# Adding the residual of an attention item on GpSimd instead of TensorE

**Profile.** One profiled execution on the slowest core, in us unless ns is written; L12 is line 12 of the kernel. 1 busy time (PEld: TensorE's weight loads), 2 busy tenths in 40 slices (PEclk: granted clock), 3 DMA queues, 4 the chain that ended last, 5 costly groups with the idle time before them and its releaser, 6 DMA issues. The chain is left out here.

```text
span 730.0 us, 15878 instructions
## 1 busy us (share of the span) xinstructions
PE 544.7 (75%) x5293; PEld 447.7 (61%) x5294; DVE 490.8 (67%) x1317; ACT 367.0 (50%) x926; POOL 390.5 (53%) x496
## 2 busy tenths in 40 slices
PE   1795899837999953379998266999704899972795
PEld 1685898824777742257776254888602677762695
DVE  4975666659998797599886560555455998965132
ACT  2352655424888620268885032655403788840363
POOL 5714233357786410588753773466616887537143
PEclk9887899965999985579999578999955899995698
DMA  4195000079950000993000112222130000012231
GB/s 140 39 335 178 1 1 0 1 121 173 172 93 2 2 0 0 214 237 74 2 2 1 42 52 55 70 77 76 37 115 0 2 17 2 29 32 100 68 98 35
DMA packets 58021, 49.20 MB, mean 67 GB/s; under 512 B 5256, under 2 KB 52046, under 8 KB 57947
## 3 DMA queue, kind: packets, MB, share of 16 engines
q1 hardware_dynamic: 53262, 39.81, 24.8%
q0 software_dynamic: 3872, 7.40, 3.0%
q10 hardware_dynamic: 816, 1.07, 0.5%
HBM read 20.19 MB, written 28.13 MB: 66 GB/s over the span
## 5 line engine op out<-in xcount | busy, mean ns | idle before, releaser
L906 POOL TENSOR_TENSOR at_exps<-at_exps,at_rtotal 128x1232 f32<-128x1232 f32 x48 | 107.9, 2247 | 59.0 <-DVE at_rtotal L962 59.0
L975 ACT ACTIVATE at_pT<-banks 77x512 f32<-77x512 f32 x192 | 103.6, 590 | 20.9 <-PE banks L1025 20.9
L1025 PE MATMUL banks<-ident,at_exps 128*77 128x128 f32 x768 | 104.8, 281 | 0.4
L1025 PEld LDWEIGHTS banks<-ident,at_exps 128*77 128x77 f32 x768 | 89.1, 152 | 10.1 <-issue 10.1
L948 DVE TENSOR_REDUCE at_mx<-banks 128x16 f32<-128x1232 f32 x48 | 67.7, 1410 | 23.0 <-PE banks L1057 22.8
L954 DVE TENSOR_TENSOR at_exps<-banks,at_mx 128x616 f32<-128x616 f32 x96 | 72.2, 794 | 12.5 <-PE banks L1025 11.8
L961 DVE TENSOR_REDUCE at_total<-at_exps 128x16 f32<-128x1232 f32 x48 | 68.4, 1425 | 1.6 <-ACT at_exps L996 1.6
L1054 PE MATMUL banks<-at_k_wide,at_qT 32*128 32x308 f32 x384 | 46.3, 556 | 28.5 <-DVE at_exps L954 26.4
L996 ACT ACTIVATE at_exps<-at_exps 128x616 f32<-128x616 f32 x96 | 64.0, 709 | 6.2 <-DVE at_exps L954 6.0
L1579 POOL DMA_INDIRECT gf_y_rows<-gf_y,gf_target x46 | 45.2, 983 | 40.3 <-DVE gf_y L1699 27.1
L1032 PE MATMUL banks<-at_pT,at_v_wide 77*32 77x128 f32 x1536 | 62.1, 280 | 0.0
(11 more groups left out here) (397 smaller groups left out, 1358.5 us busy)
## 6 DMA issues: line engine op xcount, KB each, us to landing
gf_scratch<-blank SPq DMA_DIRECT2D x19, 520.0 KB, 12.5
sf_scratch<-blank SPq DMA_DIRECT2D x9, 1028.0 KB, 18.1
gf_rows<-gf_scratch SPq DMA_DIRECT2D x23, 130.0 KB, 2.2
sf_rows<-sf_scratch SPq DMA_DIRECT2D x19, 128.5 KB, 2.1
raw_L_W<-in_L_ffn_W SPq DMA_DIRECT2D x1, 2048.0 KB, 9.6
L_W<-in_L_ffn_W SPq DMA_DIRECT2D x2, 1024.0 KB, 13.2
at_exps<-gf_y_rows SPq DMA_DIRECT2D x4, 512.0 KB, 5.6
L_We<-in_L_ffn_We SPq DMA_DIRECT2D x1, 1024.0 KB, 6.4
```

What stands on the lines that cost most here:

```text
L906: p_.tensor_tensor(e[:, :, :], e[:, :, :], spread(rtotal[n % 2][:, :], 2, S), ALU.mult).then_inc(probs_ready, 1)
L975: s.activation(pT[:, Q4 * k:Q4 * k + Q4, :], b_pT[k % 2][0:S, :], ACT.Copy).then_inc(pT_ready, 1)
L1025: last = m_.transpose(b_pT[k % 2][0:S, T * i:T * i + T], exps[n % EB][:, Q4 * k + i, :], r.ident[:, :])
```

**Old kernel.**

| what | value |
|---|---|
| median of 3 runs | 729.03 us (728.95 to 732.57) |
| the profiled execution | 731.63 us, span 730.0 us, mean granted TensorE clock 0.854 |
| PE matmul | 544.7 us, 75% of the span |
| PE weight load | 447.7 us, 61% |
| VectorE | 490.8 us, 67% |
| ScalarE | 367.0 us, 50% |
| GpSimd | 390.5 us, 53% |

**Computes.**

```python
def cond(q, k, v, tau, delta, Wq, bq, Wk, bk, Wv, bv, Wo, bo):   # layers 1, 2, 3
    qh, kh, vh = heads(q @ Wq.T + bq), heads(k @ Wk.T + bk), heads(v @ Wv.T + bv)
    scores = einsum('blhe,bshe->bhls', qh, kh) * tau + delta
    a = softmax(scores / sqrt(E), axis=-1)
    return einsum('bhls,bshd->blhd', a, vh).reshape(B, L, D) @ Wo.T + bo

x = x + cond1(layernorm(x), ctx, ctx, tau, delta, ...)
x = x + quantized_linear(layernorm(x))
x = x + cond2(...);  x = x + gated_ffn(layernorm(x))
x = x + cond3(...);  x = x + switch_ffn(layernorm(x))
```

**Patch.** The product of `x` with the identity is left out of the front bank. ScalarE evicts the item's output into one of two new buffers `upd`, and GpSimd adds `upd` to `x` in SBUF, at the step of the eviction, behind its other work on attention items but ahead of the normalisation of item t+5. Those who read the final `x` wait for GpSimd's add instead of ScalarE's eviction.

```diff
+        upd = several(2, "upd", [T, D])
...
         def x_final(engine, n):
 
-            engine.wait_ge(front_taken, fronts(n + 5))
+            engine.wait_ge(x_added, n + 1)
...
                         p_.tensor_copy(blocks[:, :, :, 0:DH], v_nat[:, n, :].rearrange("s (g j e) -> s g j e", g=4, j=4)).then_inc(v_wide_ready, 1)
+                    n = t - 5
+                    if valid(n):
+                        pool.wait_ge(front_taken, fronts(t))
+                        p_.tensor_tensor(r.x[:, n, :], upd[n % 2][:, :], r.x[:, n, :], ALU.add).then_inc(x_added, 1)
                     n = t + 5
                     if valid(n):
                         i, k = n // G, n % G
...
                     if valid(n):
-                        last = s.activation(r.x[:, n, :], b_front[:, YY], ACT.Copy)
+                        after(act, x_added, n - 1)
+                        last = s.activation(upd[n % 2][:, :], b_front[:, YY], ACT.Copy)
...
-                            m_.matmul(b_front[:, YY], r.ones3[:, :], bias("bo"), start=False, stop=False, skip_group_check=True)
-                            last = m_.matmul(b_front[:, YY], r.ident[:, :], r.x[:, n, :], start=False, stop=True, skip_group_check=True)
+                            last = m_.matmul(b_front[:, YY], r.ones3[:, :], bias("bo"), start=False, stop=True, skip_group_check=True)
```

More of the change, by code:

```diff
@@ L857, in attention @@
         order_s = sem("dve_order")
-        zeroed = sem("zeroed")
+        zeroed, x_added = sem("zeroed"), sem("x_added")
+        upd = several(2, "upd", [T, D])
         xn_ready, front_psum, front_taken = sem("xn_ready"), sem("front_psum"), sem("front_taken")
```

**Estimate beforehand.** TensorE was taken to set the pace in the three attentions, about 4.9 us per item. +8.9 - 4 us in the first and -3 to -3.5 us in each other gave about -2 us: 727 us, range 721 to 733.

**After the run.** Run time stayed within half a per cent, up by 0.49%.

The changed kernel takes 732.25 us (median of 12 runs, 730.33 to 736.9) against 728.99 us for the kernel before (727.69 to 732.57). The ratio is 1.0049, with a 95% interval of 1.0031 to 1.0067: slower by 2.3 to 4.9 us. The forecast was 727 us.

A forecast was written before the change was run, and what follows sets the result against it.

The forecast's parts named there:

- order: Start of the quantized layer: GpSimd's deviations wait behind the adds of steps 17 to 20, starting 8.9 us later.
- the sum: Whole kernel: +8.9 - 4 us in the first attention, -3 to -3.5 us in each other, about -2 us.
- The loss in the first attention: Into the quantized layer: deviations wait for the last eviction and add, to 256.2 in the old time, 8.9 us later.
- The saving per item: TensorE in the three attentions: without the identity product each item shortens by about 0.22 to 0.28 us.
- The number of items that gain: Each attention: of 16 items, 12 to 16 steps gain, giving 3 to 4 us per attention, 9 to 12 us in all.
- The adds cost next to nothing: Behind the second and third attention: first deviations come inside step 17, ahead of the adds, so next to nothing is lost.

**Why the prediction was wrong.**

The main cause of the slower time is order; the forecast had its price right, and the sum came out with the wrong sign because the adds cost some 5 us beside it, which the forecast put at next to nothing. The deviations of the quantized layer, which start VectorE's work there, stand behind GpSimd's adds of the last items, so VectorE normalised at 250.09 us instead of 247.28 us although the attention ended 6.17 us earlier. Two runs show it. The kernel before with nothing but a wait of GpSimd for the last eviction took 737.6 us, 8.9 us more than its 728.7 us. The changed kernel with the first two deviations put ahead of the last adds took 727.38 us, against 732.25 us, and that is below the kernel before (ratio 0.9974, 0.9949 to 0.9998).

- **The loss in the first attention (forecast 8.9 us): right.** With the order alone that layer grew by 8.43 us; with all of the change but TensorE's saving, by 9.01 us. With the saving, which brought the last eviction forward by 4.6 us, the net loss was 4.4 us, where the forecast had 8.9 - 4 = 4.9 us. Of the 4.6 us, 0.8 us goes with a later rise of TensorE's clock in the execution before, as told below.
- **The saving per item (0.22 to 0.28 us): right where TensorE sets the pace.** Items 12 to 14 of an attention take 4.72 us instead of 5.00 us. With a product of zeros put back in place of the identity product the kernel took 742.68 us, 10.4 us more than the changed one, and an item took 5.00 us again.
- **The number of items that gain ("12 to 16 steps"): wrong.** Steps without an output to make (the first five items) could gain nothing, and early in what follows VectorE sets the pace: its maximum, subtraction, sum and reciprocal take 1.38 + 1.50 + 1.42 + 0.25 = 4.55 us less small overlaps, and in the second attention items 5, 6 and 9 take 4.46 to 4.50 us before and after. Items 7 and 8 gain 0.54 us together, items 10 and 11 as much, and only items 12 to 15 the full 0.27 us each. So eight items gain, and up to the last item's maximum the second attention gained 2.17 us, where 3 to 4 us had been forecast. The third gained 1.76 us and the first 2.97 us; the difference goes with TensorE's clock, which rose from 1.2 to 2.4 GHz 16.6 to 17.0 us after the first maximum in most of these attentions, but after 21.5 us in the third of the changed kernel and after 22.4 us in the first of the kernel before, which took 74.92 us where its second took 74.11 us. That the whole saving still came to 10.4 us, near the 10 to 11 us that the forecast's sum used, is in part luck: the stages of the traces show 8.9 us of it, and some of that comes behind the last item's maximum.
- **The adds cost next to nothing ("so they lose next to nothing", of the stages behind the second and third attention): this step failed, and with it the sign of the sum.** With the adds, the order and no saving the kernel took 742.68 us, 5.1 us more than with the order alone (737.6 us). Inside the items they cost nothing that shows, as forecast: without the saving the three attentions took 74.87, 74.41 and 74.13 us up to the last item's maximum, against 74.92, 74.11 and 74.11 us before. The deviations of those stages do stand ahead of the adds of steps 17 to 20, as forecast. But an earlier add, of step 15, stands ahead of GpSimd's last multiplication, and the small tensor_scalars with which VectorE begins the next stage do not all end before that multiplication does: in the changed kernel a tensor_scalar of 16 columns took 3.23 us instead of 2.50 us. From the last item's maximum to the first moments it took 10.59 us instead of 9.96 us in the second layer and 10.53 us instead of 9.84 us in the third. With the order alone and no add it was 9.96 and 9.83 us again; with the adds and the product of zeros 10.79 and 10.66 us. So the adds cost it, about 0.83 us at each of these two seams by the last two comparisons; with 0.41 us for the last add of the first attention that is some 2 us of the 5.1 us, and where the rest lies the traces do not show.
- **A second loss behind it.** TensorE, done earlier and served later, now waits 2.7 to 2.8 us for the next stage's normalised rows instead of 1.3 to 1.4 us. In the second layer it then ran for some 4 us at a granted clock of 0.59, and the stage fell back by 1.3 us more. In all the traces, waits of 2.7 to 3.2 us occur five times and are followed by half clock three times; the seven shorter ones, of 0.5 to 2.2 us, never are. That the longer wait is the reason was not tried by itself.
- **The sum.** Forecast: 8.9 us for the order, less 4 us and twice 3 to 3.5 us of saving, nothing for the adds, about -2 us. In medians the runs show 8.9 us for the order, 5.1 us for the adds and a saving of 10.4 us, which leaves +3.6 us against the 728.7 us measured beside them; two of these medians rest on four runs each, so the parts are good to a few microseconds only. The traces show +4.4 us in layer 1, -1.1 us in layer 2 and -1.4 us in layer 3 to its first scatter, together +1.9 us, and 0.3 us behind that; all runs together +2.3 to +4.9 us. The one pair of traces falls short of that in part because the profiled execution of the kernel before was long: 0.8 us more went in its first attention, where the clock rose late. The rest is not accounted for; a stage without any change in it differed by up to 1.5 us between two executions.

The Trainium skill, in "SBUF — State Buffer", section "SBUF: two separate sides", says that VectorE in some of its modes and GpSimd share one pair of ports, which whichever of them starts first holds for a whole instruction while the other blocks. The tensor_scalars of 2.50 to 3.23 us agree with the blocking. In the gated layer of the changed kernel GpSimd was first: one of its multiplications ran until 383.09 us, and VectorE's instruction is recorded from 383.00 us. But VectorE got no turn at the end of that instruction: a copy, an add and a multiplication of GpSimd that start at 383.03, 383.28 and 383.69 us, each without a gap behind the last, run at their usual lengths before VectorE's ends at 386.2 us. That the shared ports are what delays the tensor_scalars was not tried by itself.

**What to carry to other kernels.**

Work that is moved to another engine goes into that engine's stream at one place, and everything behind that place waits for the moved work's inputs: look first at what the next stage has waiting in that stream, and move its first instructions ahead. Count a saving only in the items in which the relieved engine sets the pace, by the period of each item before the change, and not in all of them. And look at the seams between stages separately: half a microsecond on an engine with time to spare can sit ahead of the one instruction for which the next stage's first engine waits.

**What the runs showed of the hardware.**

- A VectorE tensor_scalar of 8 or 16 float32 columns in SBUF took 2.50, 3.23 and 3.14 us beside a GpSimd multiplication of 2.25 us, and ended within 0.06 us of the end of a GpSimd instruction. One of 23 columns with GpSimd idle took 0.16 us, and one of 16 columns that began in the last 0.1 us of a multiplication 0.12 us; one of a single column took 0.10 us beside a multiplication. Four bn_stats of 128 columns beside such a multiplication took 0.87 us, as long as with GpSimd idle.
- GpSimd's add of two 128x128 float32 tiles in SBUF takes 0.45 us (0.40 us had been estimated from the longer operations).
- TensorE ran at 1.2 GHz in the first items of every attention, where it waited for GpSimd before the first item (6.1 to 22.7 us in the kernel before) and about 2.3 us per item for VectorE, and rose to 2.4 GHz between 16 and 24 us after the first item's maximum, at a different item in different executions of the same code. Where the clock rose late, one item took 4.9 to 5.8 us instead of 4.5 us. From the first maximum to the last, the attention of one kernel took 74.11 or 74.92 us, and that of the kernel with the adds one step later 71.95 or 73.61 us, in one execution each.
